# A chunked scan: one pass of z's projection put ahead of the turn of y, and the copy of the turned x put ahead of z's activation

**Profiler page.** One profiled execution on the slowest core, in us unless ns is written; L12 is line 12 of the kernel. 1 busy time (PEld: TensorE's weight loads), 2 busy tenths in 40 slices (PEclk: granted clock), 3 DMA queues, 4 the chain that ended last, 5 costly groups with the idle time before them and its releaser, 6 DMA issues. The chain is left out here.

```text
span 2713.1 us, 63154 instructions
## 1 busy us (share of the span) xinstructions
PE 2415.5 (89%) x21026; PEld 1888.9 (70%) x21026; DVE 2139.1 (79%) x4214; ACT 1777.6 (66%) x3201; POOL 1631.4 (60%) x1450
## 2 busy tenths in 40 slices
PE   3537389999999999999999399999999999999997
PEld 3525367777777777777777377777777777777775
DVE  7775368887888788878888588887888788878886
ACT  2414267776777677777777477777777677767775
POOL 3127456665666666666666266666666666666664
PEclk9868689999999999999999799999999999999999
DMA  5839540000000000000000400000000000000001
GB/s 175 313 72 229 151 85 11 23 11 17 18 16 19 16 19 12 15 12 24 11 24 11 169 23 12 23 11 24 11 23 12 24 11 16 19 16 19 16 19 64
DMA packets 89563, 121.90 MB, mean 45 GB/s; under 512 B 12710, under 2 KB 62544, under 8 KB 88400
## 3 DMA queue, kind: packets, MB, share of 16 engines
q1 hardware_dynamic: 73196, 95.51, 10.9%
q0 software_dynamic: 10256, 13.11, 3.0%
q10 hardware_dynamic: 5780, 9.02, 1.1%
HBM read 83.38 MB, written 42.61 MB: 46 GB/s over the span
## 5 line engine op out<-in xcount | busy, mean ns | idle before, releaser
L1269 POOL TENSOR_TENSOR xdec<-xdt,gr 128x512 f32<-128x512 f32 x258 | 269.4, 1044 | 812.8 <-DVE xdt L1459 812.8
L1452 DVE SCALAR_TENSOR_TENSOR conv<-psX,gr,conv 128x256 f32<-128x256 f32 x1560 | 666.2, 477 | 69.1 <-ACT conv L1346 68.0
L1362 ACT ACTIVATE psSeg<-psSeg 128x512 f32<-128x512 f32 x520 | 302.7, 582 | 486.8 <-PE psSeg L1595 483.7
L1622 PEld LDWEIGHTS psYd<-xdt,dec 128*64 128x64 f32 x8192 | 262.0, 138 | 189.2 <-issue 189.2
L1466 DVE TENSOR_TENSOR dec<-psSeg,CBT_e 128x512 f32<-128x512 f32 x520 | 355.0, 683 | 26.3 <-ACT psSeg L1362 25.4
L1507 DVE TENSOR_TENSOR acc<-acc,psSO 128x256 f32<-128x256 f32 x258 | 108.2, 419 | 306.7 <-PE psSO L1657 306.7
L1286 POOL TENSOR_TENSOR y<-y,zs 128x512 f32<-128x512 f32 x256 | 329.4, 1287 | 20.1
L1283 POOL TENSOR_TENSOR y<-y,xt 128x512 f32<-128x512 f32 x256 | 330.5, 1291 | 0.0
L1622 PE MATMUL psYd<-xdt,dec 128*64 128x64 f32 x8192 | 298.1, 226 | 4.0 <-issue 4.0
L1346 ACT ACTIVATE conv<-psX,gr 128x256 f32<-128x256 f32 x520 | 278.3, 563 | 25.7 <-PE psX L1572 16.8
L1572 PE MATMUL psX<-xn_hi,wx_hi 128*128 128x260 f32 x1048 | 224.8, 296 | 65.7 <-issue 65.7
(11 more groups left out here) (264 smaller groups left out, 5488.7 us busy)
## 6 DMA issues: line engine op xcount, KB each, us to landing
wexp<-in_w_expert SPq DMA_DIRECT2D x32, 384.0 KB, 4.7
wst<-in_L_attn_W_in ACTq DMA_DIRECT2D x16, 512.0 KB, 3.6
wst<-in_L_attn_W_out SPq DMA_DIRECT2D x16, 512.0 KB, 3.9
wst<-in_L_attn_W_in SPq DMA_DIRECT2D x16, 512.0 KB, 3.6
gr<-grp_dram SPq DMA_DIRECT2D x18, 272.0 KB, 3.3
grp_dram<-grp SPq DMA_DIRECT2D x1, 4352.0 KB, 14.9
odd_dram<-zrow SPq DMA_DIRECT2D x1, 4224.0 KB, 26.5
segL<-acs_dram SPq DMA_DIRECT2D x264, 12.0 KB
```

Source lines behind the costliest of these rows:

```text
L1269: nc.gpsimd.tensor_tensor(xdec[n % 2][:, :, :], xdt[n % 2][:, :, :], per_head(n, 2), ALU.mult).then_inc(xdec_ok, 1)
L1362: nc.scalar.activation(psSeg[:, :, :], psSeg[:, :, :], ACT.Exp).then_inc(exp_ok, 1)
L1452: nc.vector.scalar_tensor_tensor(cacc[q % 2][:, j, :], x_bank(G, q, j)[:, k:k + SEG], const(q, j, k), cacc[q % 2][:, j, :], ALU.mult, ALU. ...
L1622: mm = nc.tensor.matmul(psYd[t0:t0 + P // 2, h, :], dec[(n // SG) % 2][:, n % SG, h, t0:t0 + P // 2], xdt[n % 2][:, h, :], start=True, sto ...
```

**Starting point.**

- time, median of 3: 2711.46 us (2709.63 to 2713.78)
- profiled execution: its time / its span: 2714.76 / 2713.1 us
- TensorE busy: 2415.5 us, 89%
- TensorE weight loads: 1888.9 us, 70%
- VectorE busy: 2139.1 us, 79%
- ScalarE busy: 1777.6 us, 66%
- GpSimd busy: 1631.4 us, 60%
- granted TensorE clock, mean of the span: 0.958 of full speed

**Task.**

```python
xn = layernorm(x)
z, xBC, dt = split(xn @ W_in)                      # z: 4096 columns, x: 4096, B and C: 128 each
x, Bt, Ct = split(silu(conv4(xBC) + conv_b))       # a convolution over 4 tokens
xdt = x * dt
Lmat = tril(exp(A_cs[l] - A_cs[s]))                # the decay inside a chunk
Y_diag = einsum(Ct, Bt, Lmat, xdt)                 # inside the chunk
states = decayed sum of outer(Bt, xdt)             # carried from chunk to chunk
Y_off = einsum(Ct, states_in, exp(A_cs))
y = (Y_diag + Y_off + x * D) * silu(z)
y = y * rsqrt(mean(y * y) + EPS) * norm_weight
out = x + y @ W_out + moe(xn)                      # the experts are done in an earlier stage
```

**Change tried.** On TensorE the three passes of z's projection are split: the wait for psZ and the first pass (two matmuls) now stand ahead of the turn of y, and the other two passes behind it. On ScalarE, in odd steps alone, the copy of the turned x goes ahead of the activation of z. No work is added or left out.

```diff
@@ ScalarE, step, odd n
                     first_tap(G, n + 4, 0)
                     first_tap(G, n + 4, 1)
+                    x_tok(G, n + 1)
                     silu_z(G, n + 1)
-                    x_tok(G, n + 1)
                     silu_x(G, n + 3)
                     squares(G, n)
                     silu_x(G, n + 4)
@@ TensorE, proj_z
                 need(pe, z_ok, at(G, n))
+                z_passes(n, 0, 3).then_inc(z_mm, 1)
+
+            def z_passes(n, i0, i1):
+
                 t0 = KC - 1 + chunk(n) * P
-                for i, (x, w) in enumerate(PASSES):
+                for i in range(i0, i1):
+                    x, w = PASSES[i]
                     for k in range(KT):
                         mm = nc.tensor.matmul(psZ[:, :], xn[x][:, k, t0:t0 + P], wz[gpar(n)][w][:, k, :],
                                               start=(i == 0 and k == 0), stop=(i == 2 and k == KT - 1))
-                mm.then_inc(z_mm, 1)
+                return mm
+
+            def begin_z(G, n):
+                if chunk(n) == 0:
+                    need(pe, wl_ok, 4 * group(G, n) + 2)
+                need(pe, z_ok, at(G, n))
+                z_passes(n, 0, 1)
+
+            def end_z(G, n):
+                z_passes(n, 1, 3).then_inc(z_mm, 1)
@@ TensorE, step
                 state(G, n)
+                begin_z(G, n + 2)
                 turn_y(G, n)
-                proj_z(G, n + 2)
+                end_z(G, n + 2)
```

**Predicted.** The prediction took TensorE to bound the scan, waiting in odd steps for ScalarE's chain. From 2711.5 us it added 5 us for the later release and 13 us for splitting z: 2729 us, range 2702 to 2756.

**After the run.** Change in run time: +0.2%.

The changed kernel takes 2715.99 us (median of 20 runs, 2709.28 to 2719.29); the kernel before, run beside it on the same chips, takes 2710.63 us (20 runs, 2706.27 to 2714.70). The ratio is 1.002, 95% interval 1.0013 to 1.0027: 5.4 us slower, a small loss that is clear of the noise. The forecast was 2729 us, 17.5 us slower than before.

A forecast was written before the change was run, and what follows sets the result against it.

The forecast's parts named there:

- the price of splitting z: TensorE, z passes split around the turn of y: changeovers cost 0.05 us in each of 256 steps, 13 us.
- TensorE sets the pace and loses time at this wait: TensorE bounds the scan; its only regular idle time is ahead of the turn of y in odd steps.
- the wait would move from the turn to the z pass: Odd steps: TensorE's first z pass waits for the activation of z, released at 2014.15 instead of 2014.11.
- the table load's place: ScalarE, odd steps: the 1.28 us load stays just before the activation of z, behind the copy.
- the chain would get longer by 0.04 us a step: ScalarE's chain in odd steps: TensorE released 0.04 us later in each of 128 steps, 5 us more.
- in even steps the turn of y and its high part: Even steps: turn and yT_hi come 0.5 us later; the output product starts 2.25 us after yT_hi, so nothing waits.
- The rival way: z pass ahead of the turn hides 0.1 us of "issue" stops, 26 us over 256 steps: 2690 us; faster given 0.2.
- The size of the wait itself: TensorE ahead of the turn of y: about 0.34 us lost in each of 128 odd steps, 44 us in all.

**Why the prediction was half right: the wait moved as forecast, the sizes were wrong.**

The forecast was 2729 us, 17.5 us more than before; 5.4 us more were measured. The step that failed is the price of splitting z, put at 0.05 us in each of 256 steps (13 us): with z split in even steps alone the kernel took 2708.18 us against 2707.94.

The main cause of the measured outcome: ScalarE frees TensorE in odd steps at the end of one chain (two taps, table load, activation of z, copy of the turned x), and the change reverses both sides of it at once. Each edit alone puts on TensorE first what ScalarE finishes first. With only the split of z on TensorE, the kernel took 2684.29 us against 2707.94, and with only the swap of copy and activation on ScalarE 2687.21 us. Together, TensorE again begins with what ScalarE finishes last. The copy is done early and nobody uses it; the z pass can't start until the activation has read psZ, the buffer of z's projection, which that pass overwrites. Before the change TensorE resumed 1.195 us after the first state matmul, after it 1.190 us; in 45 odd steps between 600 and 1400 us the weight loads waited 42.6 us for ScalarE before and 42.3 us after. With both edits kept but TensorE's old order in odd steps alone, the kernel took 2684.72 us against 2708.72. That one order decides whether the change gains 24 us or loses 5.

Point by point:

- That TensorE sets the pace and loses time at this wait was right: taking the wait away gained 21 to 24 us in three ways (the split alone, the swap alone, and both with TensorE's old order in odd steps).
- That the wait would move from the turn to the z pass was right, and so was the table load's place. The Trainium skill, "ScalarE: Activation LUTs", section "Table sets: the hidden batching unit", says that cheap functions such as copy and identity are in every set. The trace agrees: the copy runs directly behind the taps, and the 1.28 us load stands behind it, ahead of the activation.
- That the chain would get longer by 0.04 us a step (5 us in all) was wrong. I let the copy begin at the end of the taps and counted the overlap of activation and copy, 0.11 us before the change (the copy began at 2013.47, the activation ended at 2013.58), as lost. The copy began at 2013.76, 0.11 us before the taps ended at 2013.87, so the overlap was lost at one joint and came back at the other: the chain takes 3.40 us in both kernels. The Trainium skill, "ScalarE: Activation LUTs", section "What ACT_TABLE_LOAD costs", puts the overlap of successive activations at about 93 ns; these rows show 0.11 us. The term of 5 us is close to the measured 5.4 us by luck: the loss came from the restart behind the wait, below.
- That splitting z would cost 0.05 us of changeover in each of 256 steps (13 us in all) was wrong, and it is the larger error. I took the 0.08 us by which the z pass behind the turn is longer for a price paid at every change of kind (the odd step's rows give 0.55 us against 0.46 us, so 0.09 us). With z split in even steps alone the ratio to the kernel before was 0.9999 (0.9988 to 1.0011), and the even step took 2.68 us from the first state matmul to the decay product behind z with and without the split. In odd steps, too, the split costs next to nothing where it doesn't hold TensorE up: from the first state matmul to the x projection it is 2.795 us with the split alone and 2.787 us with the swap alone, which splits nothing.
- What does cost is the restart behind a wait, which the prediction put at nothing. In odd steps of the kernel that only swaps the copy and the activation, no wait holds up the turn, and from the start of the turn to the x projection it takes 2.787 - 0.963 = 1.824 us. In the kernel before, where the turn is held up, the same work takes 3.083 - 1.195 = 1.888 us, 0.064 us more. In the changed kernel, where the z pass is held up, it takes 3.123 - 1.190 = 1.933 us for the same instructions in another order: 0.109 us more than without a wait, and 0.045 us more than in the kernel before. The release came 0.005 us earlier, so the odd step lost 0.040 us up to the x projection, and 128 x 0.040 = 5.1 us against 5.4 us measured. The Trainium skill, "TensorE: Matmul & The Clock Gate", section "Step-by-step: what each phase is for", says that TensorE pulls weight loads ahead of matmuls in flight. The trace of the changed kernel agrees: in an even step the first two z weight loads began under the state matmuls, in the odd step the first began behind an idle time of 0.89 us, at 2016.31, the same time as its matmul:

```profile
2007.07 0.19 PEld L1588 LDWEIGHTS psZ<-wz_hi,xn_hi 128*128 128x128 f32 x1 [0.24 <-issue]
2007.50 0.19 PEld L1588 LDWEIGHTS psZ<-wz_hi,xn_hi 128*128 128x128 f32 x1 [0.24 <-issue]
...
2016.31 0.30 PEld L1588 LDWEIGHTS psZ<-wz_hi,xn_hi 128*128 128x128 f32 x2 [0.89 <-ACT zs L1358]
```

  That this missing head start makes up the 0.109 us, and that it is why the z pass is dearer to be held up at than the turn, is inferred; no run took it away by itself.
- That in even steps the turn of y and its high part (the rounded copy that the output product reads first) could come later and hold up nothing was right: with the split in even steps alone the time didn't change.
- The rival way, in which the z pass hides some of TensorE's stops on "issue" and the kernel gets to 2690 us, didn't come about. Between 600 and 1400 us the stops in front of the turn (25.6 us in 90) became stops in front of the z pass (23.3 us in 90), and even steps gained nothing.
- The size of the wait itself, 0.34 us a step and 44 us in all, was read by holding an odd step against an even one. They are not alike: with no wait at all the turn starts 0.96 us after the state in odd steps, where the state follows the many small matmuls of the chunk, and 0.86 us in even ones, where a decay product stands between. So 1.195 - 0.963 = 0.23 us was waiting and 0.06 us the restart; up to the x projection 3.083 - 2.79 = 0.29 us, or 37 us in 128 steps. Of that, 0.046 to 0.049 us a step (6 us) was lost again ahead of the output product, where the waits for VectorE's new state grew. With z split on TensorE alone the odd step got shorter by 0.233 us, 30 us in 128 steps, and the profiled spans by 33 us; the timed medians say 24 us, interval 19 to 28. For the spans, part of this is which executions were profiled: that of the kernel before took 2714.76 us, above its median of 2710.63, and that of the split kernel 2681.5 us, the fastest of its four. The rest of the difference stays open.

**What to carry to other kernels.**

When one engine waits for the end of another's in-order chain, reordering one side so that the first result made is the first one used can fill the wait; reordering both sides can put the wait back, as it did here. So look which link each consumer needs and follow both orders to the end before summing savings. An idle time is sized by the same stretch without the wait, not by a similar stretch with other neighbours.

**What the runs showed of the hardware that was not expected.**

- Work held up at a semaphore cost more than the idle time. In odd steps the turn of y, all three passes of z and what lies between them up to the x projection took 1.824 us where nothing was held up, 1.888 us where the turn was, and 1.933 us where the first z pass was.
- The two state matmuls of a step took 0.96 us up to the next group where they follow the 32 small matmuls, and 0.86 us where a decay product stands between.
- How long a z pass seems to take depends on its neighbours: behind the transposes 0.55 us up to the next pass, behind another z pass 0.46 us, neither of them held up.
- Two matmuls put between long state matmuls and four transposes cost nothing measurable beyond their own length: ratio 0.9999 (0.9988 to 1.0011) over 128 such splits.
